# Three of four streams of group 0 mixed on VectorE, one through ScalarE's products and TensorE

**Profile.** The page is one execution under the profiler, slowest core; times in us unless marked ns, Lnnn a source line. Parts: engine busy times, 40 slices in busy tenths (PEclk is TensorE's granted clock), DMA queues, the critical chain, the costliest instruction groups (busy, mean ns, idle before and its releaser), DMA issues. The chain is left out here.

```text
span 323.4 us, 4437 instructions
## 1 busy us (share of the span) xinstructions
PE 283.3 (88%) x1328; PEld 161.1 (50%) x1328; DVE 258.0 (80%) x1070; ACT 115.7 (36%) x265; POOL 51.2 (16%) x88
## 2 busy tenths in 40 slices
PE   0889999899989999997899995976769999987995
PEld 0445555364558556446865642435337444553552
DVE  0248801988889999999998889999999698778656
ACT  1011233062322935216501000026677566555500
POOL 8100000000000000000000000016457343590000
PEclk9999999569987999999999999999969999999899
DMA  5931680000000000000000000000000000372006
GB/s 160 253 128 24 243 357 0 0 3 0 1 0 3 0 1 0 3 0 0 1 2 0 0 4 0 0 0 0 0 3 1 0 0 0 97 227 71 3 0 259
DMA packets 8024, 14.91 MB, mean 46 GB/s; under 512 B 3144, under 2 KB 3288, under 8 KB 7616
## 3 DMA queue, kind: packets, MB, share of 16 engines
q1 hardware_dynamic: 6480, 11.84, 10.5%
q0 software_dynamic: 1232, 2.78, 3.3%
q10 hardware_dynamic: 288, 0.01, 0.0%
HBM read 9.38 MB, written 2.10 MB: 35 GB/s over the span
## 5 line engine op out<-in xcount | busy, mean ns | idle before, releaser
L1089 DVE RECIPROCAL sk_r<-sk_s 128x16 f32<-128x16 f32 x196 | 42.2, 237 | 2.4
L1085 DVE TENSOR_REDUCE sk_s<-Pm 128x16 f32<-128x64 f32 x196 | 41.9, 236 | 2.4
L1093 DVE TENSOR_TENSOR Pm<-Pm,sk_r 128x64 f32<-128x64 f32 x196 | 38.7, 220 | 2.4
L361 POOL TENSOR_SCALAR w_base<-c,d_inv 128x512 f32<-128x512 f32 x4 | 3.1, 770 | 206.5 <-DVE c L1180 206.5
L581 PE MATMUL bank<-X,fold_base 128*128 128x512 f32 x64 | 28.9, 594 | 3.7 <-DVE lg L1165 3.7
L378 PE MATMUL bank<-w_ffn,w_base 128*128 128x512 f32 (+1 forms) x96 | 31.4, 486 | 0.0
L445 PE MATMUL bank<-w,X 128*128 128x512 f32 x64 | 30.5, 604 | 0.0
L552 PE MATMUL bank<-fold_base,X 128*128 128x512 f32 x64 | 28.4, 592 | 0.0
L1112 DVE SCALAR_TENSOR_TENSOR mixed<-c,H,mixed 128x128 f32<-128x128 f32 x96 | 26.1, 336 | 0.0
L378 PEld LDWEIGHTS bank<-w_ffn,w_base 128*128 128x128 f32 x96 | 15.9, 191 | 15.3 <-issue 15.3
L806 ACT ACTIVATE bank<-l,thr_up 128x512 f32<-128x512 f32 x28 | 18.8, 681 | 9.2 <-DVE l L1196 9.0
(11 more groups left out here) (215 smaller groups left out, 490.3 us busy)
## 6 DMA issues: line engine op xcount, KB each, us to landing
w_ffn<-in_w_ffn SPq DMA_DIRECT2D x1, 2304.0 KB, 10.4
out_x<-c SPq DMA_DIRECT2D x8, 256.0 KB, 2.2
X<-in_x SPq DMA_DIRECT2D x4, 256.0 KB, 6.7
X<-in_x SPq DMA_DIRECT2D x1, 1024.0 KB, 12.2
w<-in_w POOLq DMA_DIRECT2D x1, 1024.0 KB, 9.9
w_base<-in_w_base SPq DMA_DIRECT2D x1, 1024.0 KB, 4.9
mixed<-w_base SPq DMA_DIRECT2D x16, 64.0 KB, 2.8
mixed<-w_base POOLq DMA_DIRECT2D x16, 64.0 KB, 2.4
```

What stands on the lines that cost most here:

```text
L1085: dve.tensor_reduce(sk_s[:, g], src, X_AXIS, ALU.add).then_inc(sk_step[g], 1)
L1089: dve.reciprocal(sk_r[:, g], sk_s[:, g]).then_inc(sk_step[g], 1)
L1093: dve.tensor_tensor(Pm[:, g], Pm[:, g], sk_r[:, g].unsqueeze(2 if by_col else 3).broadcast_to([P, T, NS, NS]), ALU.mult).then_inc(sk_step[ ...
```

**Starting point.**

| what | before |
|---|---|
| median of three runs | 325.87 us |
| the profiled execution's own time | 325.12 us |
| its span in the trace | 323.4 us |
| TensorE busy | 283.3 us (88%) |
| VectorE busy | 258.0 us (80%) |
| ScalarE busy | 115.7 us (36%) |
| GpSimd busy | 51.2 us (16%) |
| mean granted TensorE clock | 0.951 |
| VectorE's mixing, L1112, both groups | 96 instructions, 26.1 us, 336 ns each |
| ScalarE's products, L777 | 32 instructions, 9.4 us |
| TensorE's sums of those products, `bank<-ident,l` of L378 after 146 us | 64 matmuls, 8.5 us |
| TensorE's only wait for a score of VectorE, at L581 | once, 3.7 us, from 197.9 us |

**Computes.**

```python
H_res = (1.0 - g) * I + g * sinkhorn_log(H_res_logits)      # per token, 4 x 4
y = x_pre @ W_branch
x_mixed = jnp.einsum('btij,btjc->btic', H_res, x_streams)
y_distributed = jnp.einsum('btc,btn->btnc', y, H_post)
return (x_mixed + y_distributed).reshape(B, T, nC)
```

**Patch.**

`NS_DVE` is the number of streams that VectorE mixes in each group. Group 0 goes from two to three. From it follow, without further edits, the number of instructions in `mix(0, ...)` (32 to 48) with one step of group 1's Sinkhorn chain behind every second one (16 to 24), the products of ScalarE (32 to 16), the sums on TensorE, and the order in which TensorE takes the streams (2, 3, 0, 1 to 3, 0, 1, 2).

```diff
--- before.py
+++ after.py
@@ -37,7 +37,7 @@
 SINKHORN_ITERS, TAU_INV = 50, 10.0
 SINK_AHEAD = 19
 RSQRT_STEPS = 3
-NS_DVE = (2, NS)
+NS_DVE = (3, NS)
 MIX = tuple(n * NS * T for n in NS_DVE)
 RMS_EPS = 1.1920929e-07
 LANG_BIAS = 5.0
```

**Outcome.** Run time went up by 1.1%.

The changed kernel takes 329.52 us (median of four runs, 328.66 to 330.83) against 325.89 us of the kernel before (four runs, 325.61 to 327.48). The ratio is 1.0109, 95% interval 1.0064 to 1.0154: slower by about 1.1%. In two later comparisons of the same two kernels it was 1.0137 (1.0093 to 1.0182) and 1.0128 (1.0074 to 1.0182). Single runs of one kernel spread over 2 to 5 us, and two of the 17 runs of the kernel before that stand beside the first experiments (328.41 and 328.35 us, over 1.5% above the fastest) count in their median and not in the ratios.

The account below looks back on a forecast made before the run. VectorE was taken to bound the kernel where the change acts: 325.87 us plus 2.9 us of VectorE work and 2.8 us of TensorE clock made 331.6 us, shaded to 331.3 us, 8 in 10 between 328.3 and 333.3 us.

Parts of the forecast that it names:

- its own rival: Transposes ahead of gate2 keep or restore TensorE's clock, leaving only the VectorE term: 328.8 us; chance of within 1% 0.24.
- The longer mixing delays the update by 5.1 us: VectorE, group 0 mixing: sixteen more instructions with eight more chain steps move the update of X from 159.76 to 164.9 us.
- The eight chain steps that move into the mixing give 2.2 us back later, 2.9 us net: VectorE's leftover chain before group 1's mixing: eight steps of just under 0.28 us drop out, leaving +2.9 us.
- What ScalarE and TensorE lose is off the path: Products and sums taken from ScalarE and TensorE save nothing; TensorE's 3.7 us wait for the score shrinks.
- The clock falls in TensorE's gap and is still at half in gate2: TensorE idles 7.3 us until the mixing ends; its clock falls to about half, reaching into gate2, which VectorE awaits.
- It is at half for the first 5.5 us of gate2, +2.8 us: Gate2 on TensorE takes about 6.7 us instead of 3.95, +2.8 us, all on the path.
- the long gap: TensorE idle 7.3 us, from about 155.0 us to the mixing's end near 162.3 us, expected to bring its clock down.
- The later stretch at half clock: A later low-clock stretch of TensorE; if it also shrank, the time could be 327 us.
- the clock term: TensorE's clock at half in gate2 after its idle time: +2.8 us, a little less if the clock comes back early.

**Why the prediction was right, and where a size was off.**

The forecast was 331.3 us, 328.3 to 333.3, slower by over 1%; measured were 329.52 us at first and 330.91 and 329.35 us later.

The distances below are counted from VectorE's first mixing instruction of group 0; the closing of the chain is the end of group 1's Sinkhorn iterations, after which VectorE mixes group 1. The main cause of the outcome is that VectorE sets the pace from the mixing of group 0 to that of group 1 and was given sixteen more instructions there. With these sixteen left out, and ScalarE and TensorE still relieved of their share of the third stream, the kernel took 326.8 us beside 326.55 of the kernel before (ratio 1.0025, 0.9995 to 1.0055) and 330.91 of the changed one. Of the 4.46 us that the changed kernel is late at the closing of the chain, about 3 us are VectorE's work and the rest, 1.3 to 1.5 us, comes in with TensorE's clock at half in gate2.

The totals alone would not have told the forecast from its own rival, in which the clock costs nothing (328.8 us): the first median lies nearer to the rival. The stage times tell them apart.

1. *The longer mixing delays the update by 5.1 us.* Right: from the first mixing instruction to the update it is 18.09 us instead of 12.88, +5.21 us. With all four streams on VectorE it is 23.23 us, +10.35, twice that.

2. *The eight chain steps that move into the mixing give 2.2 us back later, 2.9 us net.* Right, within 0.15 us. From route2 to the closing of the chain the changed kernel takes 26.71 us instead of 28.77, 2.06 us less. With four streams the chain of group 1 closes 5.95 us later than before, at full clock in gate2, so one stream costs 2.98 us; between the update and that closing VectorE needs 4.40 us less for sixteen steps fewer, 0.275 us a step.

3. *What ScalarE and TensorE lose is off the path.* Right, by the kernel without the sixteen instructions: it reaches the closing of the chain after 48.30 us, as the kernel before. TensorE's 3.7 us wait for the score shrank to 1.6 us.

4. *The clock falls in TensorE's gap and is still at half in gate2.* The mechanism was right, in all three traces of the changed kernel. TensorE idled 8.3 to 8.4 us while VectorE mixed (forecast 7.3), the clock was 0.50 from 155.8 to 169.0 us in the first of them, and VectorE waited 1.28 to 1.41 us at route2, where it had not waited before. Gate2 took 5.41 us instead of 3.95, and route2 came 1.31 us later after the update than before. The stages add up: 5.21 us up to the update, 1.31 up to route2, less 2.06 up to the closing of the chain are 4.46 us. A later route2 did reach that closing: the way between the two took 26.59 to 26.72 us in every trace with three streams mixed on VectorE, also in the one with sixteen extra products on TensorE, where route2 came 1.6 us later still. *TensorE: Matmul & The Clock Gate* of the Trainium skill, in its section Terms, puts the penalty of time at the lower clock at that time multiplied by one minus the share of the clock that is passed. By that rule the 3.0 us at half in gate2 cost an estimated 1.5 us, and the trace, in which gate2 is 1.46 us longer, agrees.

5. *It is at half for the first 5.5 us of gate2, +2.8 us.* This is the step that failed, by size. It was at half for the first 3.0 to 3.3 us in the three traces, gate2 took 1.5 to 1.6 us longer, and VectorE's route2 came 1.3 to 1.4 us later for it. The 5.5 us fit a later stretch of the kernel before, in which TensorE worked nearly without a break from 238.47 us and the clock rose at 244 us. Here the transposes ran between the gap and gate2, from 161.2 to 164.0 us, also at half, and the clock rose 3.0 us into gate2. With four streams and sixteen tiles to transpose, 3.64 us long, it was back before gate2 began and that loss was nil. The longer transposes need not be the reason: with the sixteen instructions left out the same twelve tiles, 2.82 us at half, ran after a gap of 3.03 us, and the clock was back 0.3 us behind them. The same section of code can meet either clock.

The prediction also took the long gap for the cause. In the changed kernel the clock did fall in it and was not back by gate2. But with eight extra products of 512 columns filling that gap the clock stayed at 1.00 up to gate2 and fell inside it nonetheless, after a second gap of 3.47 us; gate2 took 5.61 us. With sixteen such products TensorE was busy through the long gap and idle for only 1.15 us ahead of gate2: the clock was 1.00 throughout and gate2 took 3.94 us. That it is TensorE's idle time that brings the clock down rests on this one trace beside the others. Whether gate2 would be fast if the long gap alone were gone is not shown, and what the clock costs in the total time was not isolated: the kernel with eight extra products took 330.72 us beside 329.35 of the changed one, and that with sixteen, in which VectorE waited 2.86 us for TensorE in its update, 331.75 us beside 330.91.

The later stretch at half clock, whose shrinking the prediction had named as a further way to a shorter time, is still there in the first trace of the changed kernel: four products in it took 3.78 us in both kernels.

The balance: 4.5 us later at the closing of the chain, 4.8 us at the end of the span. Of this 0.4 us arises between group 1's update and its route2, as a wait of VectorE of 0.49 us ahead of one instruction, which all five traces with three streams show and neither that with two nor that with four; its cause stays open. The medians differ by less, and the profiled pair differs by 3.5 us because the mixing happened to begin 1.3 us earlier. Over the three comparisons the medians differ by 3.6, 4.4 and 3.7 us. The forecast's 5.7 us (2.9 + 2.8), shaded to 5.4, was high by about what the clock term was oversized.

**What to carry to other kernels.**

Here work went from ScalarE (36% busy) and TensorE (88%) to VectorE (80%), and it was VectorE that the others waited for in this stage. Work may be moved to an engine only where that engine has slack in the stage: ask which engine waits for which there, not which has the fewer busy microseconds in all. Filler work that moves along with the change is no new work; count what it gives back later (here 2.1 of 5.2 us). An engine that is relieved gets gaps, and a gap in TensorE can come with half its clock for the next product that somebody waits for (gate2 5.41 us instead of 3.95), so look at every gap ahead of such a product and expect that cost to come and go with small shifts. A slow product for which nobody waited cost nothing: with the sixteen instructions left out, the eight products of L581 took 5.23 us instead of 3.70 and group 1's update came no later. *VectorE: DVE Perf Modes* of the Trainium skill, in the section on the TRN2 errata, says that each VectorE instruction that reads SBUF pays a fixed latency, so that many small tiles pay it many times. The trace agrees: a mixing instruction of 128 elements a partition lasts 0.34 us, and one of the same operation with 512 elements (L1209) 0.75 us, four times the elements in 2.2 times the time. In a row 48 mixing instructions took 12.68 us, 0.264 us each. A chain step put between two of them came cheaper than one that stands alone at 0.275 us: 32 instructions and 16 steps together took 10.25 us, which leaves an estimated 0.11 us a step.

```profile
203.57 12.68 DVE L1112 SCALAR_TENSOR_TENSOR mixed<-c,H,mixed 128x128 f32<-128x128 f32 x48
...
230.50 0.75 DVE L1209 SCALAR_TENSOR_TENSOR w_ffn<-l,thr_s 128x512 f32<-128x512 f32 x1
```

**What the runs showed of the hardware that was not expected.**

A gap in TensorE's work of nearly one length met the clock in different ways. In the kernel before it idled 3.72 us ahead of L581 and the next eight products took 3.70 us at 1.00; in the kernel without the sixteen instructions it idled 3.75 us at the same place and they took 5.23 us, the clock being at 0.50 from 202.0 to 204.8 us.

```profile
201.61 3.70 PE L581 MATMUL bank<-X,fold_base 128*128 128x512 f32 x8 [3.72 <-DVE lg L1165]
```

Gaps of 3.03 us (with the sixteen instructions left out) and 3.47 us (with eight extra products, after 14 us of nearly unbroken work) were also followed by half clock. And the same twelve transposes, 2.82 us at half clock, had full clock 0.3 us behind them in the kernel without the sixteen instructions, and only 5.2 us behind them in the changed one.

The granted clock differs between runs in code that is the same in all: from 56 to 71 us its mean was 0.54 to 0.56 in three of the eight traces and 0.66 in five, and the mixing began anywhere between 145.5 and 148.6 us. The clock can be only one source of that. The changed kernel's first two traces both have 0.66 there, and yet the second is 2.1 us behind at its first update of X (25.36 against 23.30 us) and about as much at the mixing. The kernel before, with 0.54, is 0.4 us behind the first of them at that update and 1.3 us at the mixing, so most of its delay arises on the way.

A float32 product of 512 columns took 0.87 us at full clock (sixteen in 13.90 us), and the trace counts two matmuls for each.
